# Ten groups' embedding halves taken ahead of the first gates, later weights queued behind the first stacks

**Trace summary.** The page is one execution under the profiler, slowest core; times in us unless marked ns, Lnnn a source line. Parts: engine busy times, 40 slices in busy tenths (PEclk is TensorE's granted clock), DMA queues, the critical chain, the costliest instruction groups (busy, mean ns, idle before and its releaser), DMA issues.

```text
span 553.4 us, 7015 instructions
## 1 busy us (share of the span) xinstructions
PE 510.4 (92%) x2523; PEld 220.3 (40%) x2523; DVE 440.4 (80%) x413; ACT 85.6 (15%) x110; POOL 285.0 (51%) x297
## 2 busy tenths in 40 slices
PE   7989408999998989999999999999999999999997
PEld 4334104444443434444434334444434344444443
DVE  3889517778969968778889787878899888899864
ACT  4675201010020002010030012010120200000005
POOL 5787775777777777777777777773000000000000
PEclk9999758999998999999999999999999999999999
DMA  6479999736544786354554875354557852655720
GB/s 150 145 166 205 201 229 245 178 61 165 136 100 110 175 210 143 94 140 96 136 137 121 200 164 130 96 131 130 123 115 163 189 134 60 141 123 134 174 64 1
DMA packets 49296, 77.71 MB, mean 140 GB/s; under 512 B 14514, under 2 KB 22122, under 8 KB 48110
## 3 DMA queue, kind: packets, MB, share of 16 engines
q1 hardware_dynamic: 40046, 72.53, 55.0%
q0 software_dynamic: 9216, 4.74, 5.2%
HBM read 14.30 MB, written 0.01 MB: 26 GB/s over the span
## 4 chain that ended last, share of the span: by engine, by line
PE 75%; issue 3%; DVE 3%; SPq 3%; DMA 2%; ACT 1%; DVEq 0%; ACTq 0%
PE sums L556 43%; PE Y L542 28%; SPq L419 3%; DVE Q L892 2%; DMA stack<-HL 2%; PE Y L508 2%; PE sums L520 1%; PE Y L529 1%; PE Y L667 0%; ACT L804 0%; DVE EV L867 0%; SPq L428 0%; ACT HL L811 0%; ACT HL L800 0%; ACT HL L806 0%
## 5 line engine op out<-in xcount | busy, mean ns | idle before, releaser
L892 DVE SCALAR_TENSOR_TENSOR Q<-Y,pair_bias,EV 128x1024 f32<-128x1024 f32 x264 | 324.6, 1277 | 74.2 <-PE Y L542 39.2
L492 POOL DMA_INDIRECT nat<-in_emb,xs x288 | 282.9, 982 | 91.3 <-issue 87.2
L556 PE MATMUL sums<-Q,mlpW 128*64 128x512 f32 x1104 | 259.9, 603 | 0.0
L542 PE MATMUL Y<-stack,pairW 128*128 128x512 f32 x624 | 177.5, 417 | 25.1 <-issue 18.2
L542 PEld LDWEIGHTS Y<-stack,pairW 128*128 128x128 f32 x624 | 109.0, 190 | 124.7 <-issue 79.0
L556 PEld LDWEIGHTS sums<-Q,mlpW 128*64 128x64 f32 x1104 | 70.6, 137 | 140.5 <-issue 128.1
L744 ACT CAST HL<-EV 128x1024 fp32r<-128x1024 f32 x24 | 25.0, 1047 | 174.0 <-DMA stack<-HL 148.3
L842 DVE TENSOR_SCALAR HL<-Q,H 125x2048 bf16<-125x2048 f16 x48 | 34.1, 764 | 8.2 <-ACT Q L686 4.4
L618 PE MATMUL Y<-HL,mlpW 125*32 125x512 bf16 x576 | 33.9, 380 | 1.1 <-DVE HL L842 1.1
L717 ACT COPY EV<-Y 128x1024 f32<-128x1024 f32 x9 | 9.1, 1013 | 141.1 <-PE Y L508 113.4
L873 DVE TENSOR_TENSOR HL<-EV,HL 128x1024 fp32r<-128x1024 f32 x24 | 29.2, 1215 | 1.1 <-ACT HL L744 1.1
(11 more groups left out here) (63 smaller groups left out, 97.1 us busy)
## 6 DMA issues: line engine op xcount, KB each, us to landing
stack<-HL SPq DMA_DIRECT2D x368, 128.0 KB
mix<-EV SPq DMA_DIRECT2D x24, 256.0 KB
nat<-in_emb,xs POOLq DMA_INDIRECT x288
mlpW<-in_mlp_weights SPq DMA_DIRECT2D x3, 1088.0 KB, 20.2
EV<-EV SPq DMA_DIRECT2D x24, 128.0 KB, 2.6
mlpW<-in_emb SPq DMA_DIRECT2D x6, 500.0 KB
pairW<-Q SPq DMA_DIRECT2D x8, 320.0 KB, 9.7
pairW<-EV SPq DMA_DIRECT2D x8, 320.0 KB, 15.0
```

The lines of the kernel that those rows point to most:

```text
L492: nc.gpsimd.indirect_dma_start(nat[:, nat_slot(J, n), t, r * E:(r + 1) * E], None, emb, bass.IndirectOffsetOnAxis(ap=xs[:, n * TB + t, f:f ...
L542: mm = nc.tensor.matmul(Y[slot][:, s, :], pairW[:, tile * PARTS:(tile + 1) * PARTS], stack[:, field_at(i, n)[1], s, :], start=(k == 0), st ...
L556: mm = nc.tensor.matmul(acc(n)[s * M1:(s + 1) * M1, :], mlpW[:, g, s, :], Q[:, where, s, :], start=(g == 0), stop=(g == NG - 1))
L892: nc.vector.scalar_tensor_tensor(out=Q[:, at % Q_SLOTS, :, :], in0=Y[slot][:], scalar=pair_bias[:, g:g + 1], in1=second, op0=ALU.add, op1= ...
```

**Timings so far.**

| | before |
|---|---|
| time, median of 3 runs | 552.34 us (549.13 to 552.4) |
| time of the profiled execution | 555.25 us |
| its span | 553.4 us |
| TensorE matmul busy | 510.4 us (92%) |
| VectorE busy | 440.4 us (80%) |
| ScalarE busy | 85.6 us (15%) |
| GpSimd busy | 285.0 us (51%) |
| mean granted TensorE clock | 0.971 |
| chain that ended last | TensorE 75%, issue 3%, VectorE 3% |

**Computes.**

```python
idx = x + OFFSETS                            # x: 2048 x 24, vocabulary 1000 a field
e = emb[idx]                                 # 2048 x 24 x 32
z = e.mean(axis=2)
a = relu(z @ se_w1.T)                        # 3 hidden
A = relu(a @ se_w2.T)                        # a gate for each field
v = e * A[:, :, None]

def bilinear(t):
    vi, vj = t[:, I_IDX, :], t[:, J_IDX, :]  # 276 pairs
    return ((einsum('bpe,pef->bpf', vi, bl_W) + bl_b) * vj).reshape(B, -1)

concat_p = concatenate([bilinear(e), bilinear(v)], axis=1)
h = bn_relu(concat_p @ w1 + b1, g1, be1)     # 64
h = bn_relu(h @ w2 + b2, g2, be2)            # 32
return sigmoid((h @ w3 + b3).squeeze(1))
```

**Modification.** Groups 0 to 9 of the first chunk are no longer worked as whole steps. Their side s=0 (`e`) is filled, multiplied and contracted while the hidden layer and the gates of the first chunk are made, two groups at a time in the two banks of one PSUM slot; the products lie in free places of `EV`. For this the embedding half of block 0 is split into high and low parts during the picking (in the tile `mix`, free until then), and the embedding halves of the stacks of fields 0, 1, 2 and 3 are built from there. Their side s=1 (`v`) is filled, multiplied and contracted after the gates, again two groups at a time; the transfers from `HL` that build the first four stacks of the first chunk carry that side alone. Of the pair weights two of four pieces, and of the MLP weights three of four, are now issued after the first four stacks. The high parts of the weights are kept in the stack slots 4 to 6 rather than in `Q`, so the stacks that go there wait until all high parts have been copied away; `Q` is free from the start. A pair-weight piece has one semaphore for its high and another for its low parts. Row, hidden and gate steps of the next chunks move by a few groups. The first gates of block 0 and 1 are made one block at a time, and the second block's high part is copied right after the first.

```diff
-ROWS_AT = ((8, 20, 44), (8, 24, 46), (12, 34, 50))
-HIDDEN_AT = (48, 50, 54)
+ROWS_AT = ((16, 26, 44), (8, 24, 46), (12, 34, 52))
+HIDDEN_AT = (48, 50, 55)
-GATES_AT = ((53, 54, 55), (55, 56, 57), (58, 59, 60))
-FIRST_SPLIT_AT = (60, 60, 62)
+GATES_AT = ((53, 54, 55), (55, 56, 57), (59, 60, 61))
+FIRST_SPLIT_AT = (60, 60, 63)
...
-        for g in range(NG):
+        for g in range(0 if n else EARLY, NG):
...
-        w_high = Q[:].rearrange("p k s b -> p (k s b)")[:, 0:WP].bitcast(F32R)
+        w_high = stack[:, HIGH_AT:, :, :].rearrange("p k s b -> p (k s b)")[:, 0:WP]
...
+        early_parts = mix[:].bitcast(F32R)
+        early_fields = users[0:4]
+        def early_bank(g):
+            return Y[g % 4 // 2 * 2][:, g % 2, :]
+        def early_product(g):
+            return EV[:, ev_slot(2 + g % EARLY_PLACES, 0), 1, :]
+        def late_bank(g):
+            return Y[(1, 2, 0)[g % 6 // 2]][:, g % 2, :]
...
+            def build_early(k):
+                i = early_fields[k]
+                sp.wait_ge(early_low, 1)
+                for q in range(4):
+                    sp.dma_start(stack[q * E:(q + 1) * E, field_at(i, 0)[1], 0, :].bitcast(F32),
+                                 early_parts[i * E:(i + 1) * E, q % 2, :].bitcast(F32)).then_inc(early_in[k], 16)
...
-            for c in range(W_PIECES):
-                spread_weights(c)
+            spread_high(0)
+            spread_low(0)
+            build_early(0)
             load_mlp_late(0)
-            load_mlp_late(1)
+            build_early(1)
+            spread_high(1)
+            spread_low(1)
+            build_early(2)
+            build_early(3)
...
             def build_stack(i, n):
...
+                if HIGH_AT <= at < STACK_SLOTS:
+                    for c in range(W_PIECES):
+                        sp.wait_ge(pairW_in[c], 32)
...
+                    if n == 0 and I == 0:
+                        sp.dma_start(stack[q * E:(q + 1) * E, slot, 1, :].bitcast(F32),
+                                     HL[r * E:(r + 1) * E, 0, 1, q % 2, :].bitcast(F32)).then_inc(stack_in[slot], 16)
...
                 for i in users[1:4]:
                     build_stack(i, n)
-                    if n == 0 and users.index(i) < 3:
-                        load_mlp_late(users.index(i) + 1)
                 swap(0, n)
+                if n == 0:
+                    spread_low(2)
+                    spread_low(3)
+                    load_mlp_late(1)
+                    for c in range(2, W_PIECES):
+                        spread_high(c)
+                    for c in range(2, W_PIECES):
+                        load_mlp_late(c)
...
+            def early_fill(h):
+                if h >= 2:
+                    pe.wait_ge(early_taken, 2 * (h - 1))
+                for g in (2 * h, 2 * h + 1):
...
+                    nc.tensor.matmul(early_bank(g), pairW[:, tile * PARTS:(tile + 1) * PARTS],
+                                     stack[:, field_at(i, 0)[1], 0, :], start=True, stop=True).then_inc(early_y, 1)
+            def early_contract(h):
...
+                for half, g in enumerate((2 * h, 2 * h + 1)):
+                    mm = nc.tensor.matmul(acc(0)[half * M1:(half + 1) * M1, :], mlpW[:, g, 0, :], early_product(g),
+                                          start=(h == 0), stop=False)
+                mm.then_inc(early_free, 1)
...
+            pe.wait_ge(row_whole, 5)
+            early_fill(0)
+            pe.wait_ge(spread_ready, F)
+            early_fill(1)
             gate_hidden(NPAIR - 1, 0)
+            early_contract(0)
+            early_fill(2)
+            early_contract(1)
+            early_fill(3)
+            early_contract(2)
             pe.wait_ge(up_ready, 2)
-            for k in range(NPAIR):
-                fill_gates(k, k, 0)
-            for k in range(Y_SLOTS):
-                pe.wait_ge(vn_ready, k + 1)
-                fill(steps[k], k)
+            fill_gates(0, 1, 0)
+            early_fill(4)
+            early_contract(3)
+            pe.wait_ge(early_taken, 8)
+            fill_gates(1, 2, 0)
+            early_contract(4)
+            fill_gates(2, 0, 0)
+            for h in range(5):
+                late_fill(h)
+                if h == 2:
+                    late_contract(0)
+                if h == 3:
+                    late_contract(1)
...
+            for g in range(3):
+                early_multiply(g)
             sum_hidden(0)
+            for g in range(3, 6):
+                early_multiply(g)
             split_hidden(0)
-            gate_blocks(0, 0, 0)
+            early_multiply(6)
+            first_gate(0)
+            early_multiply(7)
             low(0, 0)
-            for k in range(1, NPAIR):
-                gate_blocks(k, k, 0)
-            dve.wait_ge(bias_in, 16)
+            early_multiply(8)
+            early_multiply(9)
+            first_gate(1)
+            dve.wait_ge(early_free, EARLY // 2)
+            gate_blocks(1, 2, 0)
+            gate_blocks(2, 0, 0)
+            for g in range(EARLY):
+                if g == 6:
+                    low(1, 0)
+                late_multiply(g)
```

More of the change, by code:

```diff
@@ L23 @@
 STACK_SLOTS = 7
+HIGH_AT = 4
 Q_SLOTS = 5
@@ L36 @@
 SPREAD_AT = (0, 0, 2, 3)
-ROWS_AT = ((8, 20, 44), (8, 24, 46), (12, 34, 50))
-HIDDEN_AT = (48, 50, 54)
+EARLY = 10
+EARLY_PLACES = 4
+ROWS_AT = ((16, 26, 44), (8, 24, 46), (12, 34, 52))
+HIDDEN_AT = (48, 50, 55)
 HIDDEN_APART = 2
-GATES_AT = ((53, 54, 55), (55, 56, 57), (58, 59, 60))
-FIRST_SPLIT_AT = (60, 60, 62)
+GATES_AT = ((53, 54, 55), (55, 56, 57), (59, 60, 61))
+FIRST_SPLIT_AT = (60, 60, 63)
 SPLIT_AT = {6: 1, 22: 2, 34: 3, 45: 4, 51: 5}
@@ L187, in full_steps @@
             found.append(("group", g))
-        assert len(found) % Y_SLOTS == 0
         return found
@@ L298, in hidden_even @@
         def hidden_even(n):
-            return sums[n % 2][0:R, :]
+            return sums[n % 2 if n else 1][0:R, :]
         def hidden_odd(n):
-            return sums[n % 2][PARTS // 2:PARTS // 2 + R, :]
+            return sums[n % 2 if n else 1][PARTS // 2:PARTS // 2 + R, :]
+        early_parts = mix[:].bitcast(F32R)
+        early_fields = users[0:4]
+        assert sorted(early_fields) == [0, 1, 2, 3]
+        def early_bank(g):
[4 more added lines that the diff above has]
+            return Y[(1, 2, 0)[g % 6 // 2]][:, g % 2, :]
         def z_of(n):
@@ L324, in build @@
         w_in, hi_w, lo_w, pairW_in = sem("w_in"), sem("hi_w"), sem("lo_w"), [sem(f"pairW_in{c}") for c in range(W_PIECES)]
+        pairW_low_in = [sem(f"pairW_low_in{c}") for c in range(W_PIECES)]
         down_in, bias_in, vectors_in = sem("down_in"), sem("bias_in"), sem("vectors_in")
@@ L334, in build @@
         mixed_in = sem("mixed_in")
+        early_high, early_low, early_in = sem("early_high"), sem("early_low"), [sem(f"early_in{k}") for k in range(4)]
+        early_y, early_taken, early_free = sem("early_y"), sem("early_taken"), sem("early_free")
+        first_gated = sem("first_gated")
         y_done, q_done, q_free = sem("y_done"), sem("q_done"), sem("q_free")
@@ L375, in _, with spread_high @@
             sp.dma_start(pair_bias[:], biases).then_inc(bias_in, 16)
-            def spread_weights(c):
+            def spread_high(c):
                 cols = slice(c * WP, (c + 1) * WP)
@@ L383, in spread_weights, with spread_low @@
                                  w_high[c * E:(c + 1) * E, :].bitcast(F32)).then_inc(pairW_in[c], 16)
+            def spread_low(c):
+                cols = slice(c * WP, (c + 1) * WP)
                 sp.wait_ge(lo_w, 1)
@@ L386, in spread_weights @@
                     sp.dma_start(pairW[q * E:(q + 1) * E, cols].bitcast(F32),
-                                 w_low[c * E:(c + 1) * E, :]).then_inc(pairW_in[c], 16)
+                                 w_low[c * E:(c + 1) * E, :]).then_inc(pairW_low_in[c], 16)
+            def build_early(k):
[4 more added lines that the diff above has]
+                                 early_parts[i * E:(i + 1) * E, q % 2, :].bitcast(F32)).then_inc(early_in[k], 16)
             def load_mlp(c):
@@ L418, in build_stack @@
                         sp.wait_ge(lo_ready, n * NB + I + 1)
-                    sp.dma_start(stack[q * E:(q + 1) * E, slot, :, :].bitcast(F32),
-                                 HL[r * E:(r + 1) * E, I % 2, :, q % 2, :].bitcast(F32)).then_inc(stack_in[slot], 16)
+                    if n == 0 and I == 0:
+                        sp.dma_start(stack[q * E:(q + 1) * E, slot, 1, :].bitcast(F32),
+                                     HL[r * E:(r + 1) * E, 0, 1, q % 2, :].bitcast(F32)).then_inc(stack_in[slot], 16)
+                    else:
+                        sp.dma_start(stack[q * E:(q + 1) * E, slot, :, :].bitcast(F32),
+                                     HL[r * E:(r + 1) * E, I % 2, :, q % 2, :].bitcast(F32)).then_inc(stack_in[slot], 16)
             def swap(J, n):
@@ L433, in mix_blocks @@
                 done = n * len(mixed_groups) + P
-                if done:
```

(130 more changed lines are left out.)

**Outcome.** About level: a run takes 0.49% more time than it did.

| | before | after |
|---|---|---|
| median of 20 runs each, us | 553.56 | 553.4 |
| lowest run, us | 548.18 | 551.35 |
| ratio after to before, 95% interval | | 1.0049 (1.0025 to 1.0072) |
| profiled execution, its time and span, us | 555.25, 553.4 | 555.24, 553.4 |
| TensorE matmul busy, us | 510.4 | 514.0 |

The ratio compares runs in the faster of two states; one run of after, 821.31 us at a granted clock of 0.562, is among those left out. The change brings no gain, where 541 us was forecast: the medians are level, and the ratio lies half a per cent above 1.

A forecast was written before the change was run, and what follows sets the result against it. The prediction took the kernel, where the change acts, as bound by transfers: 20 us gained at the start, less a 7 us stall, 2 us for later rows and a slow-clock restart, left 9 to 11; forecast 541 us, range 532 to 547.

The forecast's parts named there:

- The start: At the first chunk's start, half stacks land about 3 us after issue and group 9 ends near 81 us, 20 us earlier.
- the stall at group 21: TensorE, arriving at about 100 us, waits for field 5's stack; 7 us of the 20 us gain were allowed for it.
- The sum: Postponed weights, mix and field 5's stack, 7 MB issued from about 78 us, take 24 to 32 us, landing at 102 to 110.
- What the start gains the end keeps: After the start TensorE is full, at about 1.5 us a group, so time gained at the start lasts to the end.
- The way to slower that was named: Field 5's stack and those behind it come 12 us later still, about 120 us; kernel 555 us; chance of slower 0.04.
- no change: The whole kernel's time stays within 1% of before; chance 0.09.
- two rates: Transfer rates of 218 to 293 GB/s for the 7 MB up to field 5's stack, giving 24 to 32 us.

**Why the prediction was wrong.**

The forecast was 541 us; the kernel took 553.4 us, as long as before.

**The start was right.** The forecast said that the first half stack would land about 3 us after its issue, that VectorE's half-width multiplies would set the order, and that group 9 would end near 81 us, 20 us earlier than before. Measured: issue at 67.73, first use at 71.72 (4.0 us), gate multiplies done at 73.3 where 72 was forecast, and group 9's multiply ends at 81.0 against about 101.4.

**The main cause: the stall at group 21 took 16.6 us where 7 were allowed.** The forecast put the postponed weights, the mix and field 5's stack at 7 MB and their landing at 102 to 110 us. The stack landed at about 114.5, and TensorE, out of work at 98.0 where about 100 was forecast, resumed at 114.65; the multiply of group 21 began at 116.80 against 118.86 before, so of a lead of 20.5 us 2 were left. Of the stall 3.8 us lie before the stack's issue at 101.8 and 12.9 behind it. Between 79 and 115 us the DMA engines moved 23 us x 227 GB/s + 13 us x 280 GB/s = 8.9 MB, at shares of 1.01 and 1.04. The sum had left out what shares the engines with the 7 MB: GpSimd's gathers (0.46 MB from 78 to 114.6 us) and the stacks that follow field 5's, issued from about 104 us. This is a count of bytes; no run took these bytes away by themselves.

That this stall ate the lead is shown by taking its causes away. With the late pair weights left out (2.56 MB, the groups behind 36 computed from other weights) group 21 was multiplied at 98.06, 20.8 us earlier than before, and the kernel took 546.5 us, ratio 0.988 (0.980 to 0.996). With the last two MLP pieces issued behind the next three stacks the stall fell to 10.64 us and the time to 547.5 us, ratio 0.988 (0.985 to 0.992). With the high weights issued ahead of the first stacks, so that the stack's slot, which holds them in the changed kernel until 101.8 us, was free in time, the stall was gone and the time was 546.5 us, ratio 0.988 (0.983 to 0.993). So the queue is a cause of its own: field 5's stack was there 5.2 us after its issue when the MLP pieces stood behind it, and 12.9 us after when they stood ahead. The wait for the slot is the other: it held the issue back by 7.0 us, but no run took it away with the queue left as it was. The Trainium skill, "DMA: Bandwidth & Descriptors", section "Queues, rings and completion order", says that each DMA engine consumes the descriptors of one issuing queue in the order of the ring; the 5.2 and 12.9 us agree with it.

**"What the start gains the end keeps" was the second wrong step.** It fails in two ways, of which only the first bears on the measured time.

First, a smaller loss is in the changed kernel itself. Its first chunk has 65 steps instead of 75, so the later chunks no longer start on the same one of three PSUM slots, and some steps of chunk 2 were moved. TensorE's fills waited 6.0 us for VectorE between 195 and 545 us, against 2.7 before, and the lead (how much earlier than before the mixed groups were multiplied) fell from 2.45 us at the end of chunk 0 to -0.57 at the end of chunk 3. With an empty step that makes 66, and the places of chunk 2 put back, the waits were 2.7 us again, the lead stayed at 8.8 us from the second chunk on, and the kernel took 549.2 us, ratio 0.9945 (0.9903 to 0.9987). That trace also had a shorter stall (13.25 us), so not all of its gain is the order's. The two sizes, 9.6 us too little for the stall and some 3 us for the later chunks, add up to about the 12.4 us by which the forecast was off.

Second, GpSimd's gather caps a larger lead; the changed kernel's was too small to meet it. Before, TensorE came to the rows of the next chunk after they were there. In the kernel without the late pair weights, with a lead of 20 us, it caught up with the gather at 253 us, waited 6.29 us and worked the next twelve contractions in 3.70 us instead of 2.79; 7.45 us of the lead went there. With the high weights ahead, and a lead of 15.2 us before that place, the wait was 2.22 us. So the rows were there some 13 us before TensorE needed them (estimate: lead less wait). In before GpSimd issued 79 gathers in the 100 us from 150, waiting for no other engine; a block of four fields takes 16, which is 20 us. Without the stall the lead at the end was 7.8 us and not 20.

**The way to slower that was named** (field 5's stack at 120 us, 555 us) was the right mechanism: the stack came at 114.5, and the kernel at 553.4. Its chance of 0.04, and 0.09 for no change, were too small. The forecast had the stall as a term of 7 us worked out from two rates; it should have seen that most of the gain hung on this one term, and that 9 us more would nearly undo it.

**What the two parts are worth alone.** With all pair weights and one more MLP piece ahead of the first stacks again, the early halves alone brought nothing: four runs of 551.0 to 563.1 us, beside 551.6 to 556.6 of before, and in the profiled one (563.1) TensorE had idled for 23.3 us when the first half stack landed. In that execution the early start lacked its stacks; with the weights put behind it has them, but the weights then stand in front of the fifth stack. With both repairs together (high weights ahead, MLP pieces behind) the kernel took 546.4 us, ratio 0.985 (0.977 to 0.992), not the 536 to 539 that I had expected: the stall at group 21 was gone, but TensorE waited 8.55 us for the first half stack. With the high weights ahead alone, and the same transfers ahead of that stack, it had waited 4.83 us; why the two executions differ is open, and the four runs lay between 541.0 and 547.5 us.

**What to carry to other kernels.**

When transfers are moved behind the first thing that is needed, find the next thing that is needed behind them, and work out its landing from all bytes that share the engines until then, not only from the postponed ones. A lead won early is kept only down to the next producer with a pace of its own, here the gather at 20 us a block; look up how far ahead that producer is before counting the lead in full. A change of the number of steps in a rotation of buffers shifts everything behind it: compare the waits of the later, untouched chunks too.

**Unexpected about the hardware.**

TensorE's clock kept its upper level through the rebuilt start: granted clock 1.00 from 68 to 79 us with TensorE busy 9.83 of 11 us in small pieces, where the kernel before had 0.50 in its idle stretch. In the stall it fell to 0.50 again, and the eight fills behind it took 3.43 us, where eight took 2.13 later in the same run (134.23 us).

With the same instructions up to group 21, the changed kernel had a stall of 16.62 us in its profiled execution and the kernel with the empty step one of 13.25, with full DMA engines in both (share 1.04): TensorE had the stack at 114.65 us in the one and at 110.65 in the other.
